# Third layer's sums of a graph network: TensorE's straight program becomes a loop over one chunk of seven blocks, with rings of four buffers

## What was changed

TensorE runs the third layer's sums as a loop over one chunk (51 turns and a last chunk outside). For that, every buffer that its instructions name must be the same in every chunk: marks and messages go by a ring of four with the fixed order 0, 1, 2, 3, 0, 1, 2 in a chunk, and the window `x_win` by the block's place (blocks 0 to 3 read one copy, 4 to 6 the other), each loaded by itself for every chunk. The room for the larger rings of `hot_td` and `far_now` is taken in `agg3`, which GpSimd now clears after the stage. VectorE and GpSimd stay straight.

```diff
@@ -34,6 +34,7 @@
 SPANS = ((0, 16), (16, 32), (32, 48), (48, 62))
 BATCH = 8
 WHOLE = (P - 1) // 16 * 16
+RING = (0, 1, 2, 3, 0, 1, 2)
 
 
 class Chunk:
@@ -59,6 +60,7 @@
         self.b = place % self.per_chunk
         self.slot = place % 2
         self.third = self.number % 3
+        self.ring = RING[self.b % len(RING)]
         self.h0 = self.n * self.b
         self.n = min(self.n, HB - self.h0)
         self.hs = slice(self.h0, self.h0 + self.n)
@@ -67,6 +69,16 @@
     def ahead(self, k):
         past, place = divmod(self.place + k, self.per_turn)
         return type(self)(self.turn + past, place)
+
+
+class TargetBlock(Block):
+
+
+    def __init__(self, turn, place):
+        super().__init__(turn, place)
+        self.per_turn = self.per_chunk
+        self.number = self.per_chunk * turn + place
+        self.chunk = turn
 
 
 class SourceBlock(Block):
@@ -194,16 +206,17 @@
 
         late = ExitStack()
         near3 = sb("near3", [P, HB * P // 2], BF16, late)
-        far_now = sb("far_now", [P, 2, BG * P], BF16, late)
         dl_bc = sb("dl_bc", [P, HB * P], BF16, late)
         agg3 = sb("agg3", [P, NT], F32, late)
         parts3 = sb("parts3", [P, HB, 3, YA], BF16, late)
-        hot_td = sb("hot_td", [P, 2, 2, BG * P], BF16, late)
+        spare = agg3[:, :].bitcast(BF16)
+        hot_td = spare[:, 0:8 * BG * P].rearrange("p (r k m) -> p r k m", r=4, k=2)
+        far_now = spare[:, 8 * BG * P:10 * BG * P].rearrange("p (r m) -> p r m", r=2)
         hot_d3 = sb("hot_d3", [P, 2, BG // 2, WIN, 2], BF16, late)
-        hot_s = hot_d3[:, :, :, 0:P, :]
-        msg3 = sb("msg3", [P, 3, BG, 3 * D + 1], F32, late)
+        hot_s = [hot_d3[:, r % 2, :, r // 2 * P:r // 2 * P + P, :] for r in range(4)]
+        msg3 = sb("msg3", [P, 4, BG, 3 * D + 1], F32, late)
         top3 = msg3[:, :, :, :].rearrange("p s g q -> p (s g q)").bitcast(BF16).rearrange(
-            "p (s g q t) -> p s g q t", s=3, g=BG, t=2)[:, :, :, :, 1]
+            "p (s g q t) -> p s g q t", s=4, g=BG, t=2)[:, :, :, :, 1]
         logit = sb("logit", [P, 2, BG], F32, late)
         gate = sb("gate", [P, 2, BG], F32, late)
         x_win = sb("x_win", [P, 2, 2, 3 * D], BF16, late)
@@ -311,6 +324,7 @@
         chunk_in = [[sem(f"chunk_in{q}_{s}") for s in (0, 1)] for q in range(2)]
         logits_made, gated = sem("logits_made"), sem("gated")
         nodes_zeroed, sums_cleared = sem("nodes_zeroed"), sem("sums_cleared")
+        win_in = [sem(f"win_in{half}") for half in (0, 1)]
 
         turned = {q: sem(f"turned{q}") for q in (0, 1, 3)}
         params_cleared = {q: sem(f"params_cleared{q}") for q in (1, 2)}
@@ -384,6 +398,18 @@
 
             for n in range(BLOCKS):
                 yield Block(n // 14, n % 14), BLOCKS - 1 - n
+
+        def by_chunk(eng):
+
+            with eng.Fori(0, NCH - 1) as c:
+                for place in range(BPC):
+                    yield TargetBlock(c, place), BPC
+            for place in range(BPC):
+                yield TargetBlock(NCH - 1, place), BPC - 1 - place
+
+        def last_in_ring(blk):
+
+            return next(blk.number - k for k in range(1, BPC + 1) if RING[(blk.b - k) % BPC] == blk.ring)
 
         def window_base(eng, entry):
             reg = eng.alloc_register(nc.get_next_instruction_name() + "_base")
@@ -542,14 +568,17 @@
                 sp.dma_start(far_dram[bass.ds(blk.chunk, 1), blk.b, :, :].rearrange("c p s -> (c p) s"),
                              far_now[:, blk.slot, :]).then_inc(far_out[blk.slot], 16)
 
+            def load_window(chunk, half):
+                base = window_base(sp, chunk + 1)
+                sp.dma_start(x_win[:, half, :, :], x2p_dram[bass.ds(base, WIN), :].rearrange(
+                    "(a p) f -> p a f", p=P)).then_inc(win_in[half], 16)
+
             def load_chunk(q, chunk, par):
-                base = window_base(sp, chunk + 1)
                 if q == 0:
-                    sp.dma_start(x_win[:, par, :, :], x2p_dram[bass.ds(base, WIN), :].rearrange(
-                        "(a p) f -> p a f", p=P)).then_inc(chunk_in[0][par], 16)
                     sp.dma_start(w_chunk[:, par, :], w_dram[bass.ds(chunk, 1), :, :].rearrange(
                         "c p h -> (c p) h")).then_inc(chunk_in[0][par], 16)
                 else:
+                    base = window_base(sp, chunk + 1)
                     with nc.allow_non_contiguous_dma(reason="rows of four"):
                         sp.dma_start(b_win[:, par, :, :], bp_dram[bass.ds(base, WIN), :].rearrange(
                             "(a p) f -> p a f", p=P)).then_inc(chunk_in[1][par], 16)
@@ -561,13 +590,19 @@
                              ).then_inc(stored[1], 16)
                 sp.wait_ge(stored[1], 16)
                 first = Block(0, 0)
+                load_window(0, 0)
                 load_chunk(0, 0, 0)
                 for k in range(BPC):
                     load_dl(first.ahead(k))
                 for blk, more in sweep(sp):
-                    if blk.b == 1 and more >= BPC - 1:
-                        sp.wait_ge(taken[2], blk.number)
-                        load_chunk(0, blk.chunk + 1, 1 - blk.par)
+                    if blk.b == 1:
+                        wait_alone(sp, taken[2], blk.number)
+                        load_window(blk.chunk, 1)
+                        if more >= BPC - 1:
+                            load_chunk(0, blk.chunk + 1, 1 - blk.par)
+                    if blk.b == 4 and more >= BPC - 4:
+                        wait_alone(sp, taken[2], blk.number)
+                        load_window(blk.chunk + 1, 0)
                     if more >= BPC:
                         sp.wait_ge(hot_t_made[2], 2 * blk.number + 2)
                         load_dl(blk.ahead(BPC))
@@ -684,13 +719,16 @@
             def make_last(q, at):
                 for blk, more in straight():
                     pool.wait_ge(rest_made[q], blk.number + 1)
-                    pool.tensor_tensor(msg3[:, blk.third, :, at + D:at + 2 * D], msg3[:, blk.third, :, at:at + D],
-                                       top3[:, blk.third, :, at:at + D], ALU.subtract).then_inc(msg_made[q], 1)
+                    r = blk.ring if q == 2 else blk.third
+                    pool.tensor_tensor(msg3[:, r, :, at + D:at + 2 * D], msg3[:, r, :, at:at + D],
+                                       top3[:, r, :, at:at + D], ALU.subtract).then_inc(msg_made[q], 1)
 
             def fast():
-                pool.wait_ge(stored[1], 16)
+                make_last(2, D + 1)
+                pool.wait_ge(gathered[2], BLOCKS + 2)
+                for slot in (0, 1):
+                    pool.wait_ge(far_out[slot], 16 + 16 * (BLOCKS // 2))
                 pool.memset(agg3[:, :], 0.0).then_inc(sums_cleared, 1)
-                make_last(2, D + 1)
                 make_last(3, D)
 
             def general():
@@ -966,10 +1004,12 @@
 
             def make_hot_td(q, blk):
                 dve.wait_ge(dl_in[blk.b], 16 * blk.chunk + (16 + 16 * NCH * (q - 2)))
-                dve.wait_ge(gathered[q], blk.number + 1)
-                dve.wait_ge(far_kept, 2 * blk.number + 2)
+                before = last_in_ring(blk)
+                if before >= 0:
+                    dve.wait_ge(gathered[q], before + 3)
+                    dve.wait_ge(far_kept, 2 * before + 6)
                 for k in (0, 1):
-                    v.tensor_scalar(hot_td[:, blk.slot, k, :], dl_bc[:, blk.across], part_col[:, 1 + k:2 + k], None,
+                    v.tensor_scalar(hot_td[:, blk.ring, k, :], dl_bc[:, blk.across], part_col[:, 1 + k:2 + k], None,
                                     ALU.is_equal).then_inc(hot_t_made[q], 1)
 
             def add_sums(q, table, before_chunk, par, seen):
@@ -1041,18 +1081,18 @@
 
                 def take(blk):
                     dve.wait_ge(gathered[2], blk.number + 3)
-                    dve.wait_ge(chunk_in[0][blk.par], 32 * blk.turn + 32)
-                    if blk.number >= 3:
-                        dve.wait_ge(summed[2], blk.number)
-                    v.tensor_tensor(msg3[:, blk.third, :, 0:D], banks[:, 7, 0:BG * D].rearrange(
+                    dve.wait_ge(chunk_in[0][blk.par], 16 * blk.turn + 16)
+                    if last_in_ring(blk) >= 0:
+                        dve.wait_ge(summed[2], last_in_ring(blk) + 3)
+                    v.tensor_tensor(msg3[:, blk.ring, :, 0:D], banks[:, 7, 0:BG * D].rearrange(
                         "p (g f) -> p g f", f=D),
                         w_chunk[:, blk.par, blk.h0:blk.h0 + BG].unsqueeze(2).to_broadcast([P, BG, D]),
                         ALU.mult).then_inc(taken[2], 1)
 
                 def subtract_first(blk):
                     dve.wait_ge(taken[2], blk.number + 1)
-                    v.tensor_tensor(msg3[:, blk.third, :, D + 1:2 * D + 1], msg3[:, blk.third, :, 0:D],
-                                    top3[:, blk.third, :, 0:D], ALU.subtract).then_inc(rest_made[2], 1)
```

(24 more changed lines are left out.)

## The computation

```python
def _L2_gnn_ref(x, rows, cols, vals, weight):
    gathered = x[cols] * vals[:, None]
    z = jax.ops.segment_sum(gathered, rows, num_segments=x.shape[0])
    return z @ weight

edge_index = jnp.stack([src, dst])
x = _layernorm(x + _L0_gnn_ref(x, src, dst), axis=-1)
x = _layernorm(x + _L1_gnn_ref(x, edge_attr_32, eps, W1, b1, W2, b2, edge_index), axis=-1)
x = _layernorm(x + _L2_gnn_ref(x, src, dst, edge_weight, L2_weight), axis=-1)
x = _layernorm(x + _L3_gnn_ref(x, edge_index, w_src, w_tgt, gate_bias), axis=-1)
```

## The kernel as it stood

| | |
|---|---|
| measured, median of 3 | 7737.41 us (7733.63 to 7739.77) |
| span of the profiled execution | 7738.7 us |
| PE busy over the span | 5813.0 us (75%), 120,824 matmuls |
| DVE busy | 6659.3 us (86%) |
| ACT, POOL busy | 3278.2 us (42%), 4306.1 us (56%) |
| mean granted TensorE clock | 0.858; 0.79 in 5100 to 5300 us, 1.00 in 6400 to 7600 us |
| third layer's sums | 4607.1 us (first gather) to 6275.8 us (last scatter) |
| chain of waits, 4800 to 6200 us | PE L1586 48.0%, issue 25.5%, PE L1597 24.7% |
| instruction queue q8, 4800 to 5800 us | 216 packets, 3.54 MB |
| dl_bc load, far_now store: to landing | 5.0 us, 3.8 us, 448 KB each |
| longest issue stall in 4800 to 6000 us | 3.6 us (PE L1586) |

### Its profile

How to read it: one execution, slowest core, us unless ns; L and a number is a source line. 1 busy time by engine, 2 the same in 40 slices (tenths; PEclk the granted TensorE clock), 3 DMA queues, 4 the chain that set the end, 5 groups by cost and what they waited for, 6 DMA issues and landing times.

```text
span 7738.7 us, 282748 instructions
## 1 busy us (share of the span) xinstructions
PE 5813.0 (75%) x120824; PEld 5427.7 (70%) x120824; DVE 6659.3 (86%) x7354; ACT 3278.2 (42%) x4320; POOL 4306.1 (56%) x4075
## 2 busy tenths in 40 slices
PE   5777776688888566666666667777777759999997
PEld 4666665677777466666666657777777749999997
DVE  7999998999999698999899957777777779999996
ACT  2333332344444255555555536666666630000000
POOL 5777777777777777777777613333333312222221
PEclk8888888899999688788888868888777769999997
DMA  7995111666665477777777626666666636666662
GB/s 134 176 175 87 27 27 27 166 175 176 176 176 153 128 213 208 208 209 208 207 209 208 203 79 205 209 206 210 206 204 205 206 119 201 198 197 199 199 199 89
DMA packets 1123504, 1317.04 MB, mean 170 GB/s; under 512 B 581347, under 2 KB 869283, under 8 KB 1122213
## 3 DMA queue, kind: packets, MB, share of 16 engines
q1 hardware_dynamic: 768891, 739.56, 34.5%
q10 hardware_dynamic: 250536, 508.89, 22.3%
q0 software_dynamic: 103168, 54.68, 3.0%
HBM read 902.26 MB, written 400.43 MB: 168 GB/s over the span
## 4 chain that ended last, share of the span: by engine, by line
POOL 36%; issue 24%; PE 17%; DVE 10%; DMA 7%; ACT 2%; DVEq 2%; SPq 1%; ACTq 0%; POOLq 0%
POOL slot_table L676 36%; PE banks L1586 10%; DMA slot_table<-recs,idx_now 5%; PE banks L1597 5%; DVE msg L1100 3%; DVE msg L1106 2%; DVE hot_d L953 2%; DVEq L979 1%; PE banks L1467 1%; ACT gate L1375 1%; DMA source_marks<-near_now 1%; SPq L429 1%; ACT near_now L1333 1%; DVE logit L1093 1%; DMA slot_table<-zeros 0%
## 5 line engine op out<-in xcount | busy, mean ns | idle before, releaser
L676 POOL DMA_INDIRECT slot_table<-recs,idx_now x3224 | 3283.9, 1019 | 1020.0 <-issue 934.0
L1532 PE MATMUL banks<-hot_d,msg 128*96 128x256 bf16 x15288 | 2181.4, 296 | 747.0 <-DVE msg L1035 519.8
L1532 PEld LDWEIGHTS banks<-hot_d,msg 128*96 128x96 bf16 x15288 | 1813.3, 131 | 903.2 <-DVE msg L1035 557.8
L687 POOL TENSOR_TENSOR msg<-msg 128x448 f32<-128x448 f32 x728 | 964.9, 1325 | 2082.9 <-DVE msg L1054 1044.5
L953 DVE TENSOR_TENSOR hot_d<-lodl,banks 128x2560 bf16<-128x2560 bf16 (+1 forms) x884 | 1485.4, 1680 | 0.0
L1364 ACT CAST far_now<-hot_td 128x3584 fp8e4<-128x3584 bf16 x364 | 1153.5, 3179 | 545.0 <-DVE hot_td L972 303.6
L1586 PE MATMUL banks<-x_win,hot_td 128*128 128x32 bf16 x30576 | 881.7, 181 | 273.6 <-issue 254.0
L1586 PEld LDWEIGHTS banks<-x_win,hot_td 128*128 128x128 bf16 x30576 | 829.9, 99 | 301.2 <-issue 281.8
L1333 ACT CAST near_now<-hot_t 128x1792 fp8e4<-128x1792 bf16 x364 | 613.4, 1685 | 714.0 <-DMA source_marks<-near_now 594.2
L964 DVE TENSOR_TENSOR hot_t<-lo_bc,banks 128x1280 bf16<-128x1280 bf16 (+1 forms) x884 | 806.3, 912 | 9.9 <-DMA lo_bc<-row_table 9.8
L1302 ACT CAST msg<-banks 128x480 bf16<-128x480 f32 (+1 forms) x1040 | 522.1, 554 | 630.9 <-PE banks L1532 593.7
(11 more groups left out here) (183 smaller groups left out, 8341.8 us busy)
## 6 DMA issues: line engine op xcount, KB each, us to landing
lo_bc<-row_table ACTq DMA_DIRECT2D x364, 448.0 KB
dl_bc<-row_table SPq DMA_DIRECT2D x364, 448.0 KB, 5.1
target_marks<-far_now SPq DMA_DIRECT2D x364, 448.0 KB, 3.7
dl_bc<-target_marks SPq DMA_DIRECT2D x364, 448.0 KB, 4.2
lo_bc<-row_table ACTq DMA_DIRECT2D x468, 320.0 KB
slot_table<-zeros SPq DMA_DIRECT2D x52, 1617.0 KB, 10.7
rec_in<-slot_table ACTq DMA_DIRECT2D x364, 231.0 KB
source_marks<-near_now ACTq DMA_DIRECT2D x364, 224.0 KB
```

What stands on the lines that cost most here:

```text
L676: pool.indirect_dma_start(out=slot_dram[c.number], out_offset=bass.IndirectOffsetOnAxis(ap=idx_now[:, c.slot, g:g + 1], axis=0), in_=recs[ ...
L687: pool.tensor_tensor(msg3[:, blk.third, :, at + D:at + 2 * D], msg3[:, blk.third, :, at:at + D], top3[:, blk.third, :, at:at + D], ALU.sub ...
L1532: mm = t.matmul(banks[0:3 * D, 6 + blk.par, 0:WIN], rows[:, g, :], hot[:, blk.slot, g // 2, :, g % 2], start=(blk.b == 0 and g == 0), stop ...
```

## Measured

The edit cost 3.4% of the run time.

The changed kernel takes 7998.64 us (7991.7 to 8000.79), the kernel before beside it 7735.99 us: ratio 1.0338, 95% interval 1.0327 to 1.0349. It is slower by 263 us; 7452 us had been forecast.

What follows compares the result with a forecast made beforehand. The third layer's stage was taken as bound by delivery of TensorE's unrolled program; a loop kept on the engine would save 364 x (4.58 - 3.80) = 285 us, giving 7452 us, range 7380 to 7580.

Steps and rivals of the forecast that it cites:

- the stage is bound by the delivery of TensorE's program: Third layer's sums, 4607 to 6276 us: one 16.4 KB packet and one stall per block, 402.8 us of issue idle.
- a loop of 114 KB stays because loops of 50 to 64 KB do: TensorE's seven-block loop body stays on the engine as smaller loops did, so 403 us of issue idle go; faster 0.85.
- The rival on record: TensorE's loop doesn't stay: every packet refetched, each of 51 turns adds some 3.5 us restart, about 7910 us; slower 0.12.
- rings, windows and the late clearing cost nothing: Marks' buffers remove waits that hardly cost anything; clearing moves under the node work; smaller window loads land two blocks early.
- The block when the program stays, 3.80 us: Third layer's block with the loop kept: 3.80 us instead of 4.58, over 364 blocks 285 us off.
- The pair of cast and store: ScalarE's 3.18 us cast and a store landing 3.8 us later, two buffers: about 3.7 us a block, more with closer transfers.

## Afterwards

### Why the prediction was wrong

The kernel became 3.4% slower because TensorE's loop does not stay in its instruction store, and it misses that by 94 instructions. (A packet, the unit in which the program is fetched, is 256 instructions.) Its body of 1790 instructions begins 96 behind a packet border of 256 and touches eight packets; with the one fetched ahead that is nine, and all nine are fetched again in every turn. Behind each of the 50 returns TensorE waits 6.7 us on average, and over a turn of seven blocks it idles 12.8 us for its program where the straight code idled 7.9. With the same loop begun on a border, by 161 instructions ahead of it that only wait for a semaphore already set, no packet was fetched in the loop's turns, and the kernel took 7391.19 us instead of 7998.64. With the loop made straight code again and all the rest of the change kept, it took 7758.38 us.

- **That the stage is bound by the delivery of TensorE's program** was right. Before, one packet of 256 instructions came for about every block, and TensorE idled 245.2 of 1000 us at packet borders while no engine was waited for. With the program kept on the engine these waits are gone, and a block takes 3.64 instead of 4.58 us.
- **That a loop of 114 KB stays because loops of 50 to 64 KB do** was the step that failed. The forecast set this condition ("if this one does") and gave it about 0.85, with nothing between 64 and 114 KB in the trace to bear it. It counted bytes and not packets: a body of 1790 instructions fills 6.99 packets, touches seven only when it begins within two instructions of a border, and, by the nine fetched in a turn, also needs room for one ahead. The packets touched could be counted from the trace of before, since every stall marks a border; how many the engine holds could not. By the Trainium skill ("Runtime: NRT & Kernel Launch", "Instruction fetch mechanics"), the store is 128 KiB on TensorE; the traces agree with eight held: with the loop begun 9 instructions behind a border, 39 of 50 turns ran through all eight packets of the body without a fetch, and the 11 others fetched nine each. When the loop stayed, begun on a border, the time of 7391.19 us lay in the forecast's range.
- **The rival on record, refetch of every packet and a restart each turn, about 7910 us,** was what happened. Its mechanism was right and its size low: the restart was taken as 3.5 us, the longest stall seen, and waits of 5.4 to 8.1 us came. Per turn, issue idle rose from 7.9 to 12.8 us, and 51 turns of that are 250 of the 263 us.
- **That rings, windows and the late clearing cost nothing** was nearly right: with the program straight and all the rest kept, the kernel took 7758.38 us, 0.3% more than before.
- **The block when the program stays, 3.80 us,** was a little high: 3.64 us measured with the loop begun on a border. The pair of cast and store that was named as its limit is the limit, with 88.1% of the chain of waits in 4800 to 5800 us; the store lands in 3.6 us, not later than before, although 261 instead of 206 GB/s are moved. Leaving a third of the gather out of the kept loop took only 15 us more off.

What stays open: why some packets start late behind a border; why two packets start before the first work behind a branch, and why the first of them starts up to 4.3 us (median 2.7) after it; and what makes the outcome mixed (11 returns lost of 50) when the body ends 7 instructions into the eighth packet.

### What to carry to other kernels

Where TensorE idles on "issue" at even distances of instructions and packets of the instruction queue come in step with it, the program's delivery is the limit, and a loop can lift it; but count the loop in packets touched, from where it begins, plus one ahead, and see in the queue's packets whether it stayed. If the body is close to the limit, move its start to a border, or make it shorter (a body of 1398 instructions stayed here); a loop that just misses can be slower than straight code, here by 3.4%. Once the program is kept, look for the next limit (here ScalarE's cast and its store) before taking matmuls out.

### What the runs showed of the hardware

- A loop of 1790 TensorE instructions was kept over 50 turns without one packet of the instruction queue, when it touched seven packets; touching eight, with 94 instructions in the last, it fetched nine a turn; with 7 in the last, it fetched nine in 11 of 50 turns and none in the others. Where the loop began decided over 607 us.
- Straight TensorE code idled at 184 of 217 packet borders, for up to 3.6 us, at 254 instructions in 4.58 us. In the fourth layer, at 9521 matmuls and 76 packets in 400 us (one in 5.3 us), it did not, with a granted clock of 1.00. The section "Instruction fetch mechanics" of the Trainium skill ("Runtime: NRT & Kernel Launch") calls the cost of a border mostly hidden; the trace of this stage disagrees. The fourth layer's window (us, busy time and count of PE, PEld, DVE, ACT, POOL, granted clock, share of the transfer engines, GB/s):

```profile
6900.00:7300.00 400.00, 396.00 (x9521) 388.67 (x9519) 369.92 (x470) 34.52 (x121) 105.90 (x114) 1.00 0.62 198
```

- The granted TensorE clock in 4800 to 5800 us was 0.80 before, 0.74 with the loop that was fetched again, and 0.97 with the loop that stayed, where TensorE was busy for 752, 651 and 932 of 1000 us. TensorE's busy time per block was 752.36 / 218.3 = 3.45 us at 0.80 and 932.48 / 278.5 = 3.35 us at 0.97: by this estimate the clock gave back 0.1 us of the 0.94. The rows, before, with the loop fetched again, and with the loop that stayed:

```profile
4800.00:5800.00 1000.00, 752.36 (x27512) 730.61 (x27509) 731.78 (x1093) 690.66 (x218) 373.63 (x218) 0.80 0.61 206
```

```profile
4800.00:5800.00 1000.00, 650.64 (x23408) 629.50 (x23404) 622.40 (x930) 591.41 (x187) 318.80 (x186) 0.74 0.54 180
```

```profile
4800.00:5800.00 1000.00, 932.48 (x35090) 904.97 (x35087) 947.72 (x1392) 872.13 (x279) 478.07 (x279) 0.97 0.77 261
```
